# VectorE order in batch 0 of a pre-norm linear-attention and ternary-FFN block

### What is the reference?

```
def attn(x):                       # x is layer-normalised
    Q = relu(x @ Wq.T + bq) * decay        # 16 heads of 16, decay by position
    K = relu(x @ Wk.T + bk) * decay
    V = x @ Wv.T + bv
    KV   = einsum('bhnd,bhne->bhde', K, V)
    Ksum = K.sum(axis=2)
    Z    = 1 / (einsum('bhnd,bhd->bhn', Q, Ksum)[..., None] + 1e-6)
    return (einsum('bhnd,bhde->bhne', Q, KV) * Z) @ Wo.T + bo
def ffn(x):                        # x is layer-normalised
    wu, wg, wd = ternary(W_up), ternary(W_gate), ternary(W_down)
    # ternary(w): s = mean(|w|) + 1e-8; clip(round(w / s), -1, 1) * s
    return (silu(x @ wu.T) * (x @ wg.T)) @ wd.T
x = x + attn(layernorm(x))
x = x + ffn(layernorm(x))
```

### What was edited?

One call moves up by three places in VectorE's list. The multiplication of q by z for batch 0 now follows the reciprocal that makes z, and the statistics, mean and variance of batch 1 follow it. No operation is added, taken away or changed in size, and batches 1 to 3 keep their places.

```
             q_times_ksum(0)
             sum_q(0)
             find_z(0)
+            normalise_q(0)
             norm1_stats(0, 1)
             norm1_stats(1, 1)
             norm1_var(1)
-            normalise_q(0)
             find_scale(0)
             find_scale(1)
             mask_kv(0)
```

### Where does the old version spend its time?

How to read it: one execution, slowest core, us unless ns; L and a number is a source line. 1 busy time by engine, 2 the same in 40 slices (tenths; PEclk the granted TensorE clock), 3 DMA queues, 4 the chain that set the end, 5 groups by cost and what they waited for, 6 DMA issues and landing times.

```text
span 161.8 us, 2782 instructions
## 1 busy us (share of the span) xinstructions
PE 154.6 (96%) x1006; PEld 113.0 (70%) x1006; DVE 117.4 (73%) x239; ACT 91.6 (57%) x159; POOL 98.5 (61%) x102
## 2 busy tenths in 40 slices
PE   6989899979999999999999999999999999999991
PEld 2679688959776776768678676777778566645780
DVE  0598999999997598838996686379777893336153
ACT  3338976987697904807575238641262564652730
POOL 3699899879329974685956938873041681423700
PEclk9999999999999999999999999999999999999999
DMA  5999980000000000600003000600012024001103
GB/s 160 355 401 423 413 322 6 4 0 0 2 0 6 0 0 0 129 0 4 0 2 130 4 0 0 130 0 4 0 48 82 0 57 79 0 0 72 62 0 130
DMA packets 9373, 12.24 MB, mean 76 GB/s; under 512 B 6672, under 2 KB 6672, under 8 KB 8976
## 3 DMA queue, kind: packets, MB, share of 16 engines
q1 hardware_dynamic: 9360, 12.06, 21.9%
HBM read 8.39 MB, written 2.10 MB: 65 GB/s over the span
## 4 chain that ended last, share of the span: by engine, by line
PE 80%; DVE 12%; POOL 4%; issue 1%; DVEq 1%; ACT 0%; POOLq 0%
PE down L1417 8%; PE gate L1381 8%; PE down L1418 8%; PE up L1381 8%; PE up L1385 8%; PE gate L1385 8%; DVE qz L910 2%; DVE stats L826 2%; PE bank_a L1347 2%; PE down L1443 1%; PE gate L1207 1%; PE bank_b L1364 1%; POOL decayed_b L390 1%; PE bank_b L1360 1%; PE bank_b L1361 1%; PE bank_a L1263 1%
## 5 line engine op out<-in xcount | busy, mean ns | idle before, releaser
L467 POOL TENSOR_TENSOR hid_lo<-hid,hid_hi 128x512 f16<-128x512 f32 x27 | 32.7, 1219 | 37.5 <-ACT hid_hi L654 37.4
L974 DVE SCALAR_TENSOR_TENSOR hid<-silu,hid_scale,gate 128x512 f32<-128x512 f32 x31 | 23.0, 743 | 15.2 <-ACT silu L646 7.8
L646 ACT ACTIVATE silu<-up,up_scale 128x512 f32<-128x512 f32 x32 | 22.0, 686 | 19.9 <-PE up L1385 19.7
L1417 PE MATMUL down<-qdT,hid_hi 128*128 128x256 f16 x120 | 27.9, 273 | 0.0
L1418 PE MATMUL down<-qdT,hid_lo 128*128 128x256 f16 x120 | 27.8, 273 | 0.0
L654 ACT CAST hid_hi<-hid 128x512 f16<-128x512 f32 x31 | 18.9, 616 | 4.4 <-DVE hid L974 2.0
L1417 PEld LDWEIGHTS down<-qdT,hid_hi 128*128 128x128 f16 x120 | 11.7, 98 | 4.0 <-POOL hid_lo L467 0.3
L1418 PEld LDWEIGHTS down<-qdT,hid_lo 128*128 128x128 f16 x120 | 11.8, 98 | 3.3
L841 DVE TENSOR_SCALAR y<-x_all,mv,rstd 128x256 f32<-128x256 f32 x20 | 11.0, 596 | 1.2 <-POOL rstd L401 0.9
L419 POOL TENSOR_TENSOR y_lo<-y,y_hi 128x512 fp32r<-128x512 f32 x8 | 10.8, 1352 | 1.5 <-ACT y_hi L566 1.5
L826 DVE BATCH_NORM_STATS2 stats<-x_all 128x6 f32<-128x256 f32 x32 | 11.4, 412 | 0.1
(11 more groups left out here) (217 smaller groups left out, 391.8 us busy)
## 6 DMA issues: line engine op xcount, KB each, us to landing
xT_raw<-in_xT_dram SPq DMA_DIRECT2D x3, 512.0 KB, 15.2
x_all<-in_x_dram SPq DMA_DIRECT2D x3, 512.0 KB, 15.8
out_dram<-x_all SPq DMA_DIRECT2D x3, 512.0 KB, 2.7
wu_raw<-in_w_up_dram SPq DMA_DIRECT2D x1, 1024.0 KB, 7.1
wg_raw<-in_w_gate_dram SPq DMA_DIRECT2D x1, 1024.0 KB, 9.9
wd_raw<-in_w_down_dram SPq DMA_DIRECT2D x1, 1024.0 KB, 13.4
x_all<-in_x_dram SPq DMA_DIRECT2D x2, 256.0 KB, 4.3
wvo_raw<-in_wvo_dram SPq DMA_DIRECT2D x1, 512.0 KB, 7.9
```

Of the source, the lines that this page charges most:

```text
L467: nc.gpsimd.tensor_tensor(hid_lo[:, i], hid[:, i], hid_hi[:, i], ALU.subtract).then_inc(s_hid_lo, 1)
L646: nc.scalar.activation(silu[:, e % 2], up_ps[e % 2][:], ACT.Silu, scale=up_scale[:]).then_inc(s_silu, 1)
L974: nc.vector.scalar_tensor_tensor(hid[:, e % HID_BUFS], silu[:, e % 2], hid_scale[:], gate_ps[e % 2][:], ALU.mult, ALU.mult).then_inc(s_hid, 1)
L1417: mm(ps, hid_hi[:, e % HID_BUFS, tok], qdT[:, e], start=e == 0 and (own or t % 2 == 0), stop=False, skip_group_check=True)
```

### What were the times without the change?

| | before |
|---|---|
| median of 3 runs | 163.49 us (163.16 to 163.52) |
| profiled execution, its time | 163.65 us |
| its span | 161.8 us |
| TensorE busy | 154.6 us (96%) |
| VectorE busy | 117.4 us (73%) |
| ScalarE busy | 91.6 us (57%) |
| GpSimd busy | 98.5 us (61%) |
| chain that ended last, TensorE's share | 80% |

### What happened to the run time?

About level: a run takes 0.44% more time than it did.

The changed kernel takes 164.34 us (median of 7), against 163.52 us (median of 7) for the kernel before on the same chip. The ratio is 1.0044, with a 95% interval of 1.0033 to 1.0055: by this ratio it is slower by 0.72 us (0.44% of 163.52), between 0.54 and 0.90 us. One of the seven executions took 226.12 us at a granted clock of 0.66 of full speed; the comparison leaves it out, and the other six have a median of 164.28 us. The profiled span grew from 161.8 to 162.5 us.

The account below looks back on a forecast made before the run. TensorE bounds the kernel from about 37 us, a VectorE chain before. A bias step late by 0.4 us, of which 0.25 to 0.3 reach the second normalisation, delays feed-forward 0.3 to 0.45 us: 163.8 us, range 162.9 to 164.3.

Parts of the forecast that it names:

- q/z was moved at its old price: VectorE's list, batch 0: q/z's 1.21 us go ahead of 1.34 us of statistics, making q/z ready some 2.5 us earlier.
- The stall of minus_mean: VectorE's 128x4 operation took 0.83 us, ending with GpSimd's low part of x; moved behind that, it loses 0.66 us.
- The late variance: Variance ends about 0.55 us later; through GpSimd's 1/std the bias step of k starts at 25.7 instead of 25.35 us.
- The inverse scales: TensorE's transposition waits for the second inverse scale, not q/z; the scales come earlier only by minus_mean's 0.66 us.
- The end of the second normalisation: Its last tile ends when GpSimd's low part of y does, and that low part slips by 0.4 us.
- The way to the other side: Low part of y slips behind both normalisation tiles (0.75 us, not 1.7); start 0.6 us earlier, 162.9 us; faster 0.3.

### Why was the prediction right in direction and too small?

The direction held: slower was forecast as the likeliest, and slower it was. The size did not: 0.3 us was forecast (163.8 us), 0.72 us was measured (ratio 1.0044, interval 1.0033 to 1.0055). The median of all seven executions, 164.34 us, is just past the top of the forecast's range, 164.3, and that of the six at full clock, 164.28, just inside it. The direction was luck. The forecast let q/z keep its length in the new place and still came out slower, by a late 1/std taken at its old 1.93 us. In the two runs of the new order in which q/z did keep its length, with GpSimd's subtraction cut short or replaced by a fill, 1/std took 1.02 us and the kernel was faster than the one before (163.23 and 163.16 us, ratios 0.9980 and 0.9979).

**The step that failed: q/z was moved at its old price.** The forecast took the 1.21 us that q/z had in its old place, ahead of 1.34 us of statistics. In the new place it took 2.35 us. There it starts at 20.17 us, 0.04 us behind the first of two GpSimd subtractions (the low part of x of batch 1, from 20.13 us, 1.31 us long). Q/z reads two tiles from SBUF and so do the subtractions; q/z waited for the first, and the second waited for q/z (2.29 us instead of 1.29). The old order had the statistics there, which read one tile and kept their length. The trace of the kernel before had the price: q/z of batch 2 took 2.21 us at 78.54 us, begun 0.16 us behind such a subtraction.

**The main cause, with its numbers.** That collision costs VectorE 1.14 us, and the end of the kernel follows it. With the subtraction cut to 16 of 512 columns, q/z took 1.27 us in the new order and the kernel 163.23 us; the old order with the same cut took 163.07 us. Against the kernel before these are ratios of 0.9980 and 0.9978, and the two orders can't be told apart. So q/z's collision costs the new order 1.05 us (1.0044 to 0.9980), the stall that it replaces had cost the old one 0.36 us, and the difference is the 0.7 us measured. With GpSimd writing zeros to the same tile at the same time, reading nothing, q/z took 1.22 us and the kernel 163.16 us. With the subtraction cut and three statistics put where q/z had waited, the kernel took 164.18 us, 0.92 us more than without them by the ratios (1.0036 against 0.9980).

**The stall of minus_mean: right.** The forecast said that this 128x4 operation would lose 0.66 us once it stood behind GpSimd's subtraction. It did: 0.83 us before, 0.17 after. So it was known that an instruction of VectorE can be held up beside that subtraction, and it wasn't asked of q/z, the larger instruction that moved beside it. Together, +1.14 - 0.66 + 0.17 us for the start of q/z and the statistics, it makes 0.65 us; the second inverse scale ended 0.64 us later, counted from z. The Trainium skill's page "SBUF — State Buffer", in its section "Who interferes with whom", names both kinds of VectorE instruction that exclude GpSimd: those in a 2-port mode, `tensor_scalar` among the operations that can enter one, and those with two SBUF inputs against a GpSimd operation that reads SBUF. The trace agrees on the second kind with q/z's 2.35 us against 1.22 beside a fill. For minus_mean it shows the stall but not the mode.

**The late variance: a way that was there, with wrong terms.** The forecast let the variance come 0.55 us later, 1/std take its old 1.93 us, and the bias step of k start at 25.7 instead of 25.35 us, of which 0.25 to 0.3 us reach the second normalisation. Measured, the variance started 1.74 us later (24.40 against 22.66), because q/z now stands ahead of it and took 2.35 us. 1/std took 1.02 us, because q/z no longer ran beside it. The bias step started 0.83 us later (26.18 against 25.35), and the attention sum of batch 0 took over 0.61 us of that (30.20 against 29.59). This chain is the one that ended last in the changed kernel's profile, but TensorE, held up by the late scales, reached the same sum at the same time, within a few hundredths of a us. Which of the two ways carries the delay stays open; both lie behind the slow q/z. Without the collision neither made the sum later: in the pair of runs with the cut subtraction the bias step started 0.43 us later in the new order (25.15 against 24.72 us), and the sum at 29.17 against 29.18 us.

**The inverse scales: the wait was named, the sign was not.** The forecast said that the transposition waits for the second inverse scale and not for q/z, so that making q/z earlier gains little. That held: its wait in the profile still ends with the scale. It forecast that the scale would come earlier by the 0.66 us; it came 0.61 us later, and the transposition started at 25.22 instead of 24.61 us.

**The end of the second normalisation: right, and small.** The forecast said that its last tile ends when GpSimd's low part of y does. It ends 0.16 us behind it before and 0.15 after. The pair of tiles took 1.78 us after and 1.69 before, and the low part began 0.37 us behind it instead of 0.13. That is 0.09 us of the 0.72.

**The way to the other side did not occur.** For the low part of y to slip behind both tiles it would have had to begin about 0.75 us behind their start (an estimate from a pair of tiles that took 0.73 us with nothing beside it); it began 0.37 us behind.

### What carries over to other kernels?

A duration belongs to a place: before moving a VectorE instruction, look at what GpSimd does in the stretch that it moves into, and count the tiles that both read from SBUF. The count isn't the whole test: minus_mean reads one tile and was held up too, so look also for what the same instruction took in other places of the trace (q/z: 1.21 us in batch 0, 2.21 in batch 2). One instruction of 128x4 that takes 0.83 us instead of 0.17 and ends together with a GpSimd instruction marks a stretch that a larger VectorE instruction with two SBUF inputs should keep out of. Where VectorE has no gap ahead of a wait of TensorE, putting a result earlier in its list wins nothing unless that result is the last one waited for, and as long as TensorE waits there, a stall on the way goes through to it. Where TensorE has work of its own up to that point, only part of it counts: taking the 0.66 us stall of minus_mean out of the old order gave 0.36 us.

### What did the runs show of the hardware that was not expected?

The exclusion goes in both directions, down to tiny instructions. A GpSimd subtraction of 128x16 took 0.22 us free and 0.86 us when it began inside q/z, and GpSimd's 1/std of 128x4 took 1.02 us free and 1.93 us beside q/z. A fill by GpSimd, which reads nothing, did not hold q/z up (1.22 us).

Two statistics of 0.67 us put behind q/z in the old order cost 3.8 us (ratio 1.0233). They made a second instruction, the masked kv, meet GpSimd's rounding (1.81 us instead of 0.42), and TensorE's product of it started 1.96 us later. TensorE had gaps of 0.82 and 1.20 us within about 3 us, and the granted clock was 0.50 of full speed from 28 to 31 us in the profiled execution (168.14 us). That the clock isn't all of it is seen in another execution of the same kernel, at a mean clock of 1.0, which took 166.05 us, 2.5 us above the kernel before. How the rest divides between the clock and the waits no run separates.
